# A ViT tower on one core: the second layer norm on ScalarE, an accumulating output DMA, and start flags of the maxima matmuls

**Trace summary.** How to read it: one execution, slowest core, us unless ns; L and a number is a source line. 1 busy time by engine, 2 the same in 40 slices (tenths; PEclk the granted TensorE clock), 3 DMA queues, 4 the chain that set the end, 5 groups by cost and what they waited for, 6 DMA issues and landing times. The chain is left out here.

```text
span 846.9 us, 20521 instructions
## 1 busy us (share of the span) xinstructions
PE 704.5 (83%) x6706; PEld 370.9 (44%) x6706; DVE 725.5 (86%) x1064; ACT 554.0 (65%) x844; POOL 536.9 (63%) x545
## 2 busy tenths in 40 slices
PE   3577998998999999999999999999867289995765
PEld 2343444454544445544444554444322133333443
DVE  5855899998999999999999999998774469997997
ACT  3346677666776777677677767767555178884664
POOL 1446777787777788887778888776643268871000
PEclk9899999999999999999999999999898689997999
DMA  8235666566656555565565556554543122223588
GB/s 271 57 84 113 111 141 128 117 127 120 136 130 136 143 127 115 125 139 132 132 147 127 115 120 139 132 130 94 85 72 82 37 54 47 50 50 99 181 265 249
DMA packets 245638, 102.85 MB, mean 121 GB/s; under 512 B 214496, under 2 KB 240864, under 8 KB 245600
## 3 DMA queue, kind: packets, MB, share of 16 engines
q1 hardware_dynamic: 245600, 102.37, 52.9%
HBM read 33.13 MB, written 16.78 MB: 59 GB/s over the span
## 5 line engine op out<-in xcount | busy, mean ns | idle before, releaser
L1206 DVE TENSOR_REDUCE act_all<-pair 128x4 f16<-128x1024 f32 (+1 forms) x192 | 234.6, 1222 | 31.0 <-PE pair L561 30.4
L991 POOL TENSOR_SCALAR_AFFINE_SELECT act_all<-act_all 128x512 f32<-128x512 f32 x128 | 104.9, 830 | 74.8 <-ACT act_all L852 74.8
L852 ACT ACTIVATE ffn<-pair 128x768 f32<-128x768 f32 x128 | 103.3, 807 | 69.9 <-PE pair L578 69.8
L852 ACT ACTIVATE act_all<-pair 128x768 f32<-128x768 f32 x128 | 104.1, 813 | 58.1 <-PE pair L578 58.1
L508 PE MATMUL pair<-act_all 128*128 128x256 f16 (+1 forms) x960 | 117.2, 276 | 17.5 <-DVE act_all L1253 15.4
L991 POOL TENSOR_SCALAR_AFFINE_SELECT ffn<-ffn 128x512 f32<-128x512 f32 x128 | 86.2, 674 | 64.7 <-ACT ffn L852 64.7
L508 PEld LDWEIGHTS pair<-act_all 128*128 128x128 f16 (+1 forms) x960 | 90.4, 99 | 35.8 <-issue 19.3
L1030 POOL TENSOR_TENSOR act_all<-act_all 128x1280 f16<-128x1280 f32 x31 | 82.2, 2653 | 18.9 <-ACT act_all L807 18.9
L1298 DVE TENSOR_SCALAR act_all<-act_all 128x256 f32 (+1 forms) x64 | 88.4, 1420 | 0.8 <-POOL act_all L1037 0.8
L576 PE MATMUL pair<-act_all 64*128 64x256 f16 x512 | 73.2, 282 | 14.6 <-DMA act_all<-act_all 5.0
L522 PE MATMUL pair<-act_all 128*128 128x384 f16 x384 | 75.3, 333 | 0.1
(11 more groups left out here) (132 smaller groups left out, 1440.5 us busy)
## 6 DMA issues: line engine op xcount, KB each, us to landing
act_all<-x_t SPq DMA_DIRECT2D x32, 640.0 KB, 4.2
out<-act_all SPq DMA_DIRECT2D x32, 256.0 KB, 2.6
ffn<-out SPq DMA_DIRECT2D x16, 512.0 KB, 4.7
out<-ffn SPq DMA_DIRECT2D x16, 512.0 KB, 3.2
act_all<-act_all SPq DMA_TRANSPOSE x192, 2.8
act_all<-w_down SPq DMA_DIRECT2D x1, 704.0 KB, 9.0
act_all<-w_emb SPq DMA_DIRECT2D x1, 640.0 KB, 4.0
ffn<-w_gate SPq DMA_DIRECT2D x1, 640.0 KB, 7.3
```

The lines of the kernel that those rows point to most:

```text
L852: act.activation(probs[i // 4][:, o:o + 2, 0:3, :].rearrange("p h k s -> p h (k s)"), pair[1][:, :].rearrange("p (h c) -> p h c", h=2)[:, ...
L991: pool.affine_select(out=p, in_=p, pattern=[[0, 4], [1, P]], compare_op=ALU.is_ge, fill=0.0, base=0, channel_multiplier=-1).then_inc(maske ...
L1206: dve.tensor_reduce(to, pair[2][:, :].rearrange("p (k g t) -> p k g t", k=2, g=n_), AX.X, ALU.max).then_inc(unit_reduced, 1)
```

**Starting point.**

| what | value |
|---|---|
| median of 3 runs | 851.62 us |
| the profiled execution's own time | 848.58 us |
| its span | 846.9 us |
| PE / DVE / ACT / POOL busy | 83% / 86% / 65% / 63% |
| 300 to 500 us (attention): PE / DVE / ACT / POOL busy | 184.72 / 187.10 / 141.49 / 156.88 us |
| 680 to 765 us (pass B): the same | 83.39 / 80.88 / 73.46 / 66.85 us |
| 780 to 847 us (pass C): the same | 44.41 / 60.78 / 38.82 / 0.00 us |

**Task.**

```python
h = patches(x) @ W.T + b                         # 32 images, 256 tokens, 588 -> 256, f32
h = h + attn(layernorm(h))                       # 16 heads, 4 KV heads of 16, RoPE, causal softmax
h = h + ffn(layernorm(h))                        # 256 -> 704 -> 256, fake-quantised

def layernorm(x, eps=1e-05):
    return (x - mean(x)) / sqrt(var(x) + eps)    # over the 256 features

def ffn(x):
    xq = act_fake_quant(x, clip_x)               # one scale: max |x| over all images and tokens
    gate = xq @ weight_fake_quant(w_gate).T
    up = xq @ weight_fake_quant(w_up).T
    a = act_fake_quant(silu(gate) * up, clip_down)   # again one scale over everything
    return a @ weight_fake_quant(w_down).T
```

**Patch.**

1. The second layer norm's last step goes from VectorE, `(h1 - mean) * rstd`, to ScalarE, `rstd * h1 + shift2`, two steps of the pipeline later (`x + -3` for `x + -1`). VectorE computes `shift2 = -mean * rstd`, in one buffer.
2. In pass C the scaled down product is no longer added by VectorE to a loaded copy of `out`; GpSimd issues a DMA that adds it to `out` in HBM, from four rotating buffers.
3. Of the matmuls that write parts of one maxima bank, only the first of a piece has the start flag.

```diff
--- before.py
+++ after.py
@@ -206,6 +206,7 @@
         var2 = part(TB)
         rstd2s = part(TB)
         neg_half = part(TB)
+        shift2 = part(TB)
         sums = part(TB * HEADS).rearrange("p (b h a) -> p b h a", b=TB, a=1)
 
         gate_n = ffn[:, 0:IM * D].rearrange("p (m e) -> p m e", m=IM)
@@ -227,8 +228,7 @@
                 for k in range(2)]
         silu = [ffn[:, 2560 + 512 * k:3072 + 512 * k] for k in range(3)]
         up_sb = [ffn[:, 4096 + 512 * k:4608 + 512 * k] for k in range(2)]
-        h_in = [ffn[:, 1024 * k:1024 * (k + 1)].rearrange("p (t e) -> p t e", t=GTT) for k in range(4)]
-        scaled = ffn[:, 4096:5120]
+        scaled = [ffn[:, 1024 * k:1024 * (k + 1)].rearrange("p (t e) -> p t e", t=GTT) for k in range(4)]
 
 
         q8 = [w.rearrange("p c i -> p (c i)").bitcast(INT8) for w in (wg_t, wu_t)]
@@ -291,6 +291,7 @@
         stats2_done = sem("stats2_done")
         var2_ready = sem("var2_ready")
         rstd2_ready = sem("rstd2_ready")
+        shift2_ready = sem("shift2_ready")
         xn2_ready = sem("xn2_ready")
         peak_ready = sem("peak_ready")
         scales = sem("scales")
@@ -310,14 +311,12 @@
         silu_ready = sem("silu_ready")
         act_ready = sem("act_ready")
         act_peak = sem("act_peak")
-        g_loaded = [sem(f"g_loaded{k}") for k in range(4)]
         a_quantised = sem("a_quantised")
         aq_ready = sem("aq_ready")
         down_done = sem("down_done")
         down_scaled = sem("down_scaled")
-        y_ready = sem("y_ready")
         down_scale_ready = sem("down_scale_ready")
-        y_stored = [sem(f"y_stored{k}") for k in range(4)]
+        y_added = [sem(f"y_added{k}") for k in range(4)]
 
         CONSTS, FFN_WEIGHTS = 16 * 6, 16 * 7
         out_rows = out.rearrange("b (t p) e -> p b t e", p=P)
@@ -446,33 +445,8 @@
             for k in range(2):
                 sp.wait_ge(xq_turned[k], 8 * NG)
 
-            sp.wait_ge(act_ready, len(DVE_M) * NG)
-            sp.wait_ge(act_by_pool, len(POOL_M) * NG)
-
-            def load_g(g, slot):
-                sp.dma_start(h_in[slot], out_grp[:, g]).then_inc(g_loaded[slot], 16)
-
-            def store_g(turn, slot, load=True):
-
-                g = 4 * turn + slot
-                sp.wait_ge(y_ready, g + 1)
-                sp.dma_start(out_grp[:, g], h_in[slot]).then_inc(y_stored[slot], 16)
-                if load:
-                    other = (slot + 2) % 4
-                    sp.wait_ge(y_stored[other], 16 * (turn if slot < 2 else turn + 1))
-                    load_g(g + 2, other)
-
-            for g in range(4):
-                load_g(g, g)
-            for g in range(4):
-                store_g(0, g, load=(g >= 2))
-            with sp.Fori(1, NG // 4 - 1) as i:
-                for slot in range(4):
-                    store_g(i, slot)
             for slot in range(4):
-                store_g(NG // 4 - 1, slot, load=(slot < 2))
-            for slot in range(4):
-                sp.wait_ge(y_stored[slot], 16 * (NG // 4))
+                sp.wait_ge(y_added[slot], 16 * (NG // 4))
 
 
         @block.tensor
@@ -539,7 +513,7 @@
                             kv = 2 * p + j
                             rows = slice(32 * kv, 32 * kv + 32)
                             pe.matmul(max_bank[j][:, g * P:(g + 1) * P], max_op[rows, 0, g, :],
-                                      max_op[rows, 0, 4, :], start=True, stop=False, skip_group_check=True)
+                                      max_op[rows, 0, 4, :], start=(g == 0), stop=False, skip_group_check=True)
                 else:
 
                     for g in range(2):
@@ -547,7 +521,7 @@
                             kv = 2 * (p % 2) + j
                             rows = slice(32 * kv, 32 * kv + 32)
                             pe.matmul(max_bank[j][:, g * TOKENS:(g + 1) * TOKENS].rearrange("p (b t) -> p b t", b=TB),
-                                      max_op[rows, 1, 2 * (p // 2 - 1) + g, :], max_op[rows, :, 4, :], start=True,
+                                      max_op[rows, 1, 2 * (p // 2 - 1) + g, :], max_op[rows, :, 4, :], start=(g == 0),
                                       stop=False, skip_group_check=True)
 
                 halves = (slice(0, 64), slice(64, 128)) if p % 2 == 0 else (slice(64, 128), slice(0, 64))
@@ -866,6 +840,14 @@
                 wait(act, on_turned[w.parity - 1], (w + -1).half * 16 + 16)
                 act.activation(on_parts[:, 0], on.rearrange("p b e -> p (b e)"), ACT.Copy).then_inc(on_high_ready, 1)
 
+            def normalise2(x):
+
+                w = x + -3
+                act.wait_ge(shift2_ready, w.n + 1)
+                for tb in range(TB):
+                    act.activation(h_of(w, tb), h1[w.parity][:, tb, :], ACT.Identity, bias=shift2[:, tb:tb + 1],
+                                   scale=rstd2s[:, tb:tb + 1]).then_inc(xn2_ready, 1)
+
             def weights_turned_copy():
                 for k, t in enumerate((wg_t, wu_t)):
                     act.wait_ge(weights_turned, k + 1)
@@ -919,6 +901,8 @@
                     exp_pair(late, 6)
                     o_copy(late, 0)
                     exp_pair(late, 7)
+                if (x + -3).exists():
+                    normalise2(x)
                 if x.known and x.n == -2:
                     weights_turned_copy()
 
@@ -1061,7 +1045,7 @@
                 if (x + 2).exists():
                     power(var_ready, (x + 2).n, rstd, var, rstd_ready, read["qkv"])
                 if (x + -2).exists():
-                    power(var2_ready, (late + -1).n, rstd2s, var2, rstd2_ready)
+                    power(var2_ready, (late + -1).n, rstd2s, var2, rstd2_ready, xn2_ready)
 
             over_images(pool, step)
 
@@ -1101,6 +1085,16 @@
                 if g + 2 < NG:
                     widen_x(g + 2)
                 multiply(g, POOL_M[1])
+
+            def add_to_out(g):
+
+                pool.wait_ge(down_scaled, g + 1)
+                pool.dma_start(out_grp[:, g], scaled[g % 4], accum_op=ALU.add).then_inc(y_added[g % 4], 16)
+
+            for g in range(NG):
+                add_to_out(g)
+            for slot in range(4):
+                pool.wait_ge(y_added[slot], 16 * (NG // 4))
 
 
         @block.vector
@@ -1257,6 +1251,7 @@
             def residual(x):
                 w = x + -1
                 wait(dve, h1_stored[w.parity], w.half * 16)
+                wait(dve, xn2_ready, w.n * 2 - 2)
                 dve.wait_ge(done["out"], w.n + 1)
                 fence(dve)
                 dve.scalar_tensor_tensor(h1[w.parity].rearrange("p b e -> p (b e)"),
@@ -1290,17 +1285,19 @@
                 dve.tensor_scalar(var2, mv2[:, :, 1], EPS, None, ALU.add).then_inc(var2_ready, 1)
                 dve.engine_nop().then_inc(stats2_done, 1)
 
-            def normalise2(x):
+            def shift2_of(x):
 
                 w = x + -1
                 dve.wait_ge(rstd2_ready, w.n + 1)
+                wait(dve, xn2_ready, w.n * 2)
                 for tb in range(TB):
-                    dve.tensor_scalar(h_of(w, tb), h1[w.parity][:, tb, :], mv2[:, tb, 0:1], rstd2s[:, tb:tb + 1],
-                                      ALU.subtract, ALU.mult).then_inc(xn2_ready, 1)
+                    op = dve.tensor_scalar(shift2[:, tb:tb + 1], mv2[:, tb, 0:1], rstd2s[:, tb:tb + 1], -1.0,
+                                           ALU.mult, ALU.mult)
+                op.then_inc(shift2_ready, 1)
 
             def peak_of(x):
 
-                w = x + -1
+                w = x + -3
                 dve.wait_ge(xn2_ready, w.n * 2 + 2)
                 fence(dve)
                 dve.tensor_reduce(peak[:, bass.ds(w.n, 1)], h_of(w), AX.X, ALU.max,
@@ -1347,8 +1344,9 @@
                 if (x + 3).exists():
                     norm_moments(early)
                 if (x + -2).exists():
-                    normalise2(late)
-                    peak_of(late)
+                    shift2_of(late)
+                if (x + -3).exists():
+                    peak_of(x)
                 if (x + 2).exists():
                     low(x)
                 if (x + -1).exists():
@@ -1424,29 +1422,20 @@
                 dve.tensor_scalar(q8[k][:, lo:hi], act_all[:, bass.ds(g * A_COLS + lo, hi - lo)], small[:, 13:14],
                                   QMAX, ALU.mult, ALU.min).then_inc(a_quantised, 1)
 
-            def scale_down(g, k):
+            def scale_down(g, k, slot):
 
                 dve.wait_ge(down_done, g + 1)
-                if not isinstance(g, int) or g >= 1:
-                    dve.wait_ge(y_ready, g)
-                dve.tensor_tensor(scaled.rearrange("p (a e) -> p a e", a=GTT),
-                                  pair[k][:, :].rearrange("p (a e) -> p a e", a=GTT),
+                dve.tensor_tensor(scaled[slot], pair[k][:, :].rearrange("p (a e) -> p a e", a=GTT),
                                   down_row[:, :].rearrange("p (a e) -> p a e", a=1).to_broadcast([P, GTT, D]),
```

(12 more changed lines are left out.)

**Estimate beforehand.** The prediction took a closed loop of TensorE, VectorE and ScalarE to bound the attention stage, and VectorE pass C: 851.6 + 98 (about 28 steps) + 3 (lead-out) - 8 (pass C) is 945 us, range 915 to 968 us.

**Effect.** Faster: a run takes 2.7% less time than it did.

The changed kernel takes 828.85 us (median of 4 runs, 823.98 to 832.01) beside 851.26 us before: a ratio of 0.973, 95% interval 0.967 to 0.979. It is 22 us faster; the forecast was 945 us. The profiled execution has a span of 828.0 us (846.9 before).

A forecast was written before the change was run, and what follows sets the result against it.

The forecast's parts named there:

- The loop that was assumed: Attention stage: VectorE waits before `shift2` for ScalarE's normalisation behind the last exponential, idle over 6 us; step 3.4 us longer.
- The prediction's other case: Attention: ScalarE done before VectorE's wait, 23 us gained, pass C 17: 812 us; faster by over 1%: chance 0.04.
- up to 17 us was said, and 8 us taken: Pass C: VectorE is the limit; taking off its add is worth up to 17 us, 8 us taken as gained.
- The doubt about the accumulating DMA: Pass C: 512 KB for each group may not keep a pace of 3 us, and the last DMA lies at the end.

**Why the prediction was wrong.**

**The step that failed: which image the new wait is for.** The changed kernel has VectorE compute `shift2 = -mean * rstd` into one buffer, which may be overwritten only when ScalarE has normalised the image before with it. The prediction said that `shift2_of(x)` works on image x-1 and so must wait until ScalarE has normalised image x-2, which ScalarE does behind the last exponential of its step x+1; 3.5 us a step, 98 us in all. But the step calls it as `shift2_of(late)`, with `late = x - 1`, and the function subtracts one more: it works on image x-2 and waits for image x-3, which ScalarE normalised a whole step before. In the trace that normalisation had ended at 395.10 us, `shift2` ran at 406.31 us with no wait, and over the whole run VectorE waited once in front of it, 0.8 us. An offset was read from the function and not from its call. The error was of one image, and it turned a gain into the forecast of a loss of 11%, 945 us; 828.85 us was measured.

**The loop that was assumed exists, and costs more.** With ScalarE's normalisation put one step later, so that the assumed wait is there, VectorE idled 6.69 us in front of `shift2` (over 6 was said) and the kernel took 990.98 us. But a step lasted 23.94 us where it was 18.57 us: 5.4 us more, and not the 3.4 us that were worked out (the sum took 3.5). TensorE's 4.48 us of idle time in each step was followed by slow matmuls, at a granted clock of 0.56: eight of them took 1.94 us where they take 1.06 us else, 1.5 us a step in all.

**Why the kernel got faster.** Two independent causes: TensorE waits less for VectorE in the attention stage (7.7 us of the profiled execution's 18.9 us), and in pass C, where VectorE was the limit, its add is gone (11.2 us). The norm on ScalarE alone gave a ratio of 0.985, 840.17 us; the accumulating DMA alone 0.989, 841.9 us; together they multiply to the 0.973 that was measured. The start flags alone gave 0.998 with an interval that holds 1: nothing, as the prediction said.

**The attention stage: 3.25 us taken off VectorE, 0.6 us gained.** The step went from 18.57 to 17.97 us. TensorE was nearly full before (184.7 us busy of 200) and waited for VectorE's reduction in front of the second maxima piece, 9.7 us over the run. That wait went away, 0.46 us a step, and the next piece came 0.15 us sooner, some 4 us over 27 steps (an estimate): the 14 us by which the last full step came sooner. The rest of VectorE's freed time did not help. The two operations that compute the low parts now ran beside GpSimd operations and took 0.87 and 0.71 us where they took 0.68 and 0.28 us, 0.6 us a step, `shift2` cost 0.3 us, and 1.85 us a step became idle time in front of them, until ScalarE has filled the stack. With ScalarE's norm left out altogether nothing moved further (828.74 us, the same step), so what ScalarE took over lies in its gaps. TensorE is now busy 190 us of 200, and of its idle time 6.6 us, 0.6 us a step, is still a wait for VectorE (for the normalised attention output, L1247); that nothing but TensorE limits the step is not shown. The prediction's other case, that the wait is met in time and a step gains 0.8 us, 23 us in all, had the right mechanism; the step gained 0.6 us, and the stage 7.7 us.

**Part of that was given back.** Up to the output projection that stood at 583.76 us before and 569.73 us after, the stage had gained 14 us; at its end 7.7 us. The last steps took 95.1 us where they took 88.7 us. This is what the traces have from that projection to the end of the stage:

| kernel | last steps | granted clock | TensorE busy |
|---|---|---|---|
| before | 88.7 us | 0.85 | 59.75 us |
| the norm on ScalarE alone | 90.2 us | 0.85 | 60.19 us |
| the whole change | 95.1 us | 0.77 | 64.53 us |
| the whole change, plain store in pass C | 94.0 us | 0.81 | 62.11 us |
| the whole change without ScalarE's norm | 93.6 us | 0.79 | 63.49 us |

So the last steps lost in every kernel whose norm had left VectorE, 1.4 us at the same clock and 4.9 to 6.4 us at a lower one. The lower clock came in all three traces of the whole change and its variants, so it is not the chance of one execution; TensorE's longer busy time is 4.8 of the 6.3 us lost. Why the clock is lower there stays open. The norm alone had less to give back, as its start came later: the stage as a whole gained 7.2 to 9.3 us in all four.

**Pass C: up to 17 us was said, and 8 us taken.** It gave 11.2 us. VectorE was the limit, as said, and the group went from 3.98 to 3.00 us, 14.7 us for the loop. The doubt about the accumulating DMA was half right: it keeps the pace of 3 us, with the DMA engines at 9 tenths, and the tail behind the loop grew by 3.9 us. From the end of VectorE's last operation to the end of the span it was 3.5 us before and 9.1 us after, and 5.6 us with a plain store through GpSimd. So of the 5.6 us lost there the adding cost 3.5 us and the way through GpSimd 2.2 us (of one execution each; with the adding, others had 8.4 to 8.9 us), and VectorE's last add, no longer needed, gave 1.7 us back. The Trainium skill, page "DMA: Bandwidth & Descriptors", section "SWDGE vs HWDGE vs iDMA", ties adding in a DMA to GpSimd's queue and says that the queues issued from SyncE and ScalarE have the faster setup. These traces agree: a plain store ended 5.6 us behind VectorE through GpSimd and 3.5 us behind it through SyncE.

**What to carry to other kernels.**

In a software pipeline work out the image of each function from its call and its body together, and write it beside every wait before pricing a loop; one image decides between no wait and a closed loop. Work taken off an engine is worth the waits of the full engine for it, here 0.6 us of 3.25 us. An accumulating DMA that replaces load, add and store frees the engine, but look at its landing time against the pace of the loop, and price the last one from the end of the last operation ahead of it.

**What the runs showed of the hardware.**

- The two VectorE operations of the norm took 3.25 us while a GpSimd operation ran beside them, and 0.73 us in the lead-out with GpSimd idle:

```profile
661.73 0.73 DVE L1298 TENSOR_SCALAR act_all<-act_all 128x256 f32<-128x256 f32 x2
```

  Over the run one of the two took from 0.41 to 2.72 us. Most of what the change took off VectorE was thus waiting, not work. The Trainium skill, page "SBUF — State Buffer", section "SBUF: two separate sides", has GpSimd and some operations of VectorE share a pair of ports, which whoever starts first holds for its whole instruction. This trace agrees: the long pair ran from 396.00 to 399.25 us, and GpSimd's operation of 2.67 us beside it from 396.43 to 399.10.
- An accumulating DMA of 512 KB took 6.8 us from issue to landing and kept the DMA engines at 9 tenths at one in 3.00 us; the plain one took 3.4 us and left the engines half idle.
- GpSimd was busy 1.80 us with the issue of such a DMA beside VectorE's quantising and 1.28 us without it; the quantising (128x1536) took 1.16 us beside it and 1.01 us before the change.
- ScalarE's operation of 256 columns took 0.59 us on the mean, where 0.4 us was estimated from 0.62 us for 512: the halved width did not halve the time.
- TensorE's eight f32 matmuls took 1.06 us at the full clock (2.4 GHz, granted 1.00) and 1.94 us after 4.48 us idle, where the granted clock was 0.56: 1.8 times as long, near the ratio of the two levels, 2.4 and 1.2 GHz.
